# Graph-attention and expert kernel: three group buffers of gathered rows in place of two, SyncE's loads and stores interleaved, and TensorE's three steps of every second pair in reverse order

## The chip, the cores and the metric

One Trainium2 chip, one of its NeuronCores. The metric is the device time in microseconds (us) of one execution of the whole program. Engines are named as in the profile: PE is TensorE's matmul row and PEld its weight load, DVE is VectorE, ACT is ScalarE, POOL is GpSimd, SP is SyncE. SPq is SyncE's own queue of instructions, which here issues nearly all DMA transfers.

## The reference

Two layers of a graph transformer convolution over 3125 nodes and 50000 edges sorted by destination, each with 4 heads of 64 channels, then a layer of 8 experts of which each node takes 2. The edge part is what the change touches:

```python
q = (x @ Wq + bq).reshape(n, H, C)
k = (x @ Wk + bk).reshape(n, H, C)
v = (x @ Wv + bv).reshape(n, H, C)
e = (edge_attr @ We).reshape(-1, H, C)
kj = k[src] + e
vj = v[src] + e
logits = jnp.einsum('ehc,ehc->eh', q[dst], kj) / np.sqrt(C)
m = jax.lax.stop_gradient(jax.ops.segment_max(logits, dst, num_segments=n))
ex = jnp.exp(logits - m[dst])
denom = jax.ops.segment_sum(ex, dst, num_segments=n)
a = ex / (denom[dst] + 1e-16)
agg = jax.ops.segment_sum(vj * a[:, :, None], dst, num_segments=n)
return agg.reshape(n, H * C) + x @ Ws + bs
```

## The kernel before

The program runs: `setup_and_first` (layer norm, the first k, v, q and skip products, and index tables), `edge_pass` 1, `chain_pass` 1 and `node_blocks` "middle" (partial sums joined, the products of layer 2), `edge_pass` 2, `chain_pass` 2, `last_blocks`, `route` and `experts`. The two edge passes run the same code on other weights.

An edge pass works on 440 slots. A slot is one tile of 128 edges against one window of 64 destination nodes. Ten slots are a group (`G = 10`), and a group is five pairs of slots (`PAIRS = 5`); there are 44 groups (`HALVES`). Every engine runs `stages`: one stage for each group `u`, and in it one step for each pair `p`. The order is written out by hand on each engine and is kept in step by semaphores.

A stage overlaps two groups: the first part of group `u` (gather, features, queries, logits) and the last part of group `u - 1` (maxima, weights, sums, store). By engine:

- SP (lines 842 to 874) loads for group `u + 1` the gather indices (`index`, line 205), the rows of node numbers (`rows_of_nodes`, line 200, two DMAs) and the ten feature tiles (`features`, line 210). For each tile it first reads the tile's number into a register (`tile_of`, line 194, a register load with a bound check). Then it issues five stores of partial sums (`store`, line 849): pairs 3 and 4 of group `u - 2` and pairs 0 to 2 of group `u - 1`. It waits on `s_ee` for all joins of group `u - 1` before it starts a stage.
- POOL (line 888) issues two indirect gathers for each pair into `work[par]`, one of two group buffers. It waits until the sums of the same pair two groups earlier are done.
- PE takes, at each pair, three steps in one order: `features` two pairs ahead (line 907, K = 112 rows, all 128 columns), `queries` one pair ahead (lines 919 and 922, two matmuls on 64 rows each, side by side), `sums` one pair behind (line 934, two matmuls on 64 columns each, side by side). Once a stage it turns the logits (`turn_logits`, line 942, "TL" below) and the maxima (`turn_maxima`, line 950, "TM" below). `queries` waits for the product of the pair before it, since there is one `ps_q`; `features` waits for the join two pairs before.
- DVE (lines 1104 to 1128) at each pair: `product` (1055), `join` of the next pair (1044), `logits` (1062); once a stage two scans (1072, 1076), `maxima` (1085, 1087), `turned_hot` (1101) and `windows` (1094).
- ACT (lines 1015 to 1032) at each pair: a copy of the odd query window two pairs ahead (1005), at pair 0 the exponentials (1025), then `weigh` of pair `p` of group `u - 1` (eight activations, 987), then `evacuate`, the copy of the sums of the pair before that (997). The sums of a pair wait for its `weigh`.

"Par" is the group's parity; "even" and "odd" group below mean `u` even and odd. The loop body holds two stages and is run 20 times in a pass. The sums of the last pair of group `u - 1` are taken at pair 0 of stage `u + 1`, and the sums of its pair 0 at pair 1 of stage `u`.

```python
for p in range(PAIRS):
    if has_a and p + 2 < PAIRS:
        features(u, par, half2, p + 2)
    if has_a and p + 1 < PAIRS:
        queries(u, par, p + 1, window_of(te, u, 0, p + 1))
    if has_c and p:
        sums(u - 1, 1 - par, p - 1)
    elif has_c and not early(u, 2):
        sums(u - 2, par, PAIRS - 1)
```

## Time and profile before

| | |
|---|---|
| median of 3 runs | 2314.47 us (2313.47 to 2319.22) |
| the profiled execution | 2311.24 us |
| its span (first to last instruction) | 2309.1 us |
| PE busy | 1974.4 us (86%) |
| DVE busy | 1647.8 us (71%) |
| ACT busy | 1409.6 us (61%) |
| POOL busy | 1234.7 us (53%) |
| mean granted TensorE clock | 0.930 |

The span is one execution of the program, taken by the hardware profiler. Busy time of PE includes time in which a matmul's record is open, so that a busy PE is not PE at its peak. Register, branch, semaphore and DMA-issuing instructions are not counted as busy, so SP has no share in this table. The granted clock is given in parts of full speed: 1.00 is 2.4 GHz and 0.50 is 1.2 GHz. The two edge passes take from about 137 to 906 us and from about 1110 to 1850 us of the span.

### The profile page before, as it was taken

To read this page: it belongs to the slowest core of one execution; us is meant where nothing else is said; L and a number is where in the kernel's file an instruction comes from. 1 tells how busy PE (TensorE), PEld (TensorE's weight loads), DVE (VectorE), ACT (ScalarE), POOL (GpSimd) and SP (SyncE) were. 2 spreads that over 40 slices of the span, in tenths; PEclk is the share of its full clock that TensorE was granted. 3 is DMA by queue.
4 is the path that set the end of the run, shared out by engine and by line. 5 is a ranking of instruction groups with operands and counts; after the bars stand their busy time and mean duration, and the time that the engine had idled before them with its cause. 6 is when DMAs were issued, how large, how long until landed. Compare 5 with 4: busy or idle time off the path is not lost. (4 is left out here: it accounts for less than half of the span.)

```text
span 2309.1 us, 52666 instructions
## 1 busy us (share of the span) xinstructions
PE 1974.4 (86%) x9157; PEld 1205.0 (52%) x9158; DVE 1647.8 (71%) x2878; ACT 1409.6 (61%) x5010; POOL 1234.7 (53%) x1271
## 2 busy tenths in 40 slices
PE   5889999999999995677999999999999842489886
PEld 2356555555655552333565555555565522456664
DVE  7678888887887885586888888888888728622221
ACT  1238887887888885122688888888788826211111
POOL 4256655655665562364666656666565427055554
PEclk9999999999999997699999999999999955599998
DMA  5668888888888884565888888888888666523332
GB/s 172 171 213 253 254 253 251 251 250 250 257 250 247 256 253 140 184 184 146 257 258 258 251 258 249 250 259 252 244 260 255 212 193 155 168 48 52 54 52 36
DMA packets 346240, 476.53 MB, mean 206 GB/s; under 512 B 66943, under 2 KB 279399, under 8 KB 346186
## 3 DMA queue, kind: packets, MB, share of 16 engines
q0 software_dynamic: 87648, 237.00, 38.1%
q1 hardware_dynamic: 257726, 238.12, 32.7%
q10 hardware_dynamic: 812, 0.83, 0.1%
q8 instruction: 17, 0.28, 0.0%
q14 instruction: 37, 0.30, 0.0%
HBM read 399.50 MB, written 94.38 MB: 214 GB/s over the span
## 5 line engine op out<-in xcount | busy, mean ns | idle before, releaser
L888 POOL DMA_INDIRECT e_work<-kv_table,e_si x880 | 899.9, 1023 | 597.3 <-PE e_ps_s L934 324.8
L907 PE MATMUL e_ps_e<-e_we,e_ft 112*128 112x256 f32 x3520 | 886.3, 395 | 63.3 <-DMA e_ft<-in_ft 37.0
L987 ACT ACTIVATE e_work<-e_work 128x64 f32<-128x64 f32 x3520 | 888.4, 335 | 11.3
L907 PEld LDWEIGHTS e_ps_e<-e_we,e_ft 112*128 112x128 f32 x3520 | 639.2, 191 | 285.6 <-issue 148.0
L1044 DVE TENSOR_TENSOR e_work<-e_work,e_ps_e 128x1024 f32<-128x1024 f32 x440 | 533.9, 1213 | 44.4 <-DMA e_work<-kv_table,e_si 42.9
L1055 DVE TENSOR_TENSOR e_prod<-e_work,e_ps_q 128x512 f32<-128x512 f32 x440 | 297.9, 677 | 95.1 <-issue 93.8
L919 PE MATMUL e_ps_q<-q,e_hotT 64*128 x880 | 306.7, 429 | 15.5 <-issue 13.4
L1005 ACT COPY e_q_odd<-q 64x256 f32 x440 | 176.8, 402 | 220.6 <-issue 190.2
L934 PE MATMUL e_ps_s<-e_work,e_seg 128*64 128x264 f32 x1760 | 300.3, 420 | 11.7 <-issue 11.7
L922 PE MATMUL e_ps_q<-e_q_odd,e_hotT 64*128 64x256 f32 x880 | 306.9, 429 | 0.0
L1062 DVE TENSOR_REDUCE e_lg<-e_prod 128x8 f32<-128x512 f32 x440 | 299.3, 680 | 3.0
L919 PEld LDWEIGHTS e_ps_q<-q,e_hotT 64*128 64x128 f32 x880 | 129.8, 185 | 160.5 <-issue 160.5
L997 ACT COPY e_res<-e_ps_s 128x264 f32<-128x264 f32 x440 | 161.4, 367 | 64.9 <-PE e_ps_s L934 64.1
L934 PEld LDWEIGHTS e_ps_s<-e_work,e_seg 128*64 128x64 f32 x1760 | 88.7, 137 | 162.1 <-issue 158.0
L1821 ACT ACTIVATE x_hid<-x_ps_t 128x512 f32<-128x512 f32 x57 | 34.0, 597 | 213.4 <-PE x_ps_t L1780 210.0
L1733 POOL DMA_INDIRECT out<-x_y,x_rows x57 | 90.4, 1586 | 102.2 <-DMA out<-x_y,x_rows 66.8
L1844 DVE TENSOR_TENSOR x_pre<-x_ps_h,b 128x512 f32<-128x512 f32 x57 | 39.4, 691 | 145.3 <-PE x_ps_h L1770 145.3
L922 PEld LDWEIGHTS e_ps_q<-e_q_odd,e_hotT 64*128 64x128 f32 x880 | 129.8, 185 | 0.0
L1770 PE MATMUL x_ps_h<-w,x_zT 128*128 x228 | 113.2, 619 | 15.9 <-ACT x_zT L1815 11.7
L1101 DVE TENSOR_SCALAR e_hotT<-e_drow,own_n 128x640 f32<-128x640 bf16 x88 | 49.2, 559 | 93.9 <-DMA e_drow<-local_dst 86.6
L1790 PE MATMUL x_ps_y<-w,x_hid 128*128 x456 | 107.8, 379 | 0.8 <-ACT x_hid L1821 0.8
L1790 PEld LDWEIGHTS x_ps_y<-w,x_hid 128*128 128x128 f32 x456 | 86.6, 190 | 36.6 <-issue 27.8
(259 smaller groups left out, 1668.1 us busy)
## 6 DMA issues: line engine op xcount, KB each, us to landing
e_ft<-in_ft SPq DMA_DIRECT2D x880, 112.0 KB
partials<-e_res SPq DMA_DIRECT2D x440, 132.0 KB
e_drow<-local_dst SPq DMA_DIRECT2D x176, 80.0 KB
e_work<-kv_table,e_si POOLq DMA_INDIRECT x880
kv_table<-first_outs SPq DMA_DIRECT2D x25, 256.0 KB
kv_table<-middle_outs SPq DMA_DIRECT2D x25, 256.0 KB
w<-in_w1x SPq DMA_DIRECT2D x8, 512.0 KB, 10.3
w<-in_w2x SPq DMA_DIRECT2D x8, 512.0 KB, 9.6
```

Source lines behind the costliest of these rows:

```text
L888: nc.gpsimd.indirect_dma_start(work[:, par, i, p, KAT:SLOT], None, tables["kv"], bass.IndirectOffsetOnAxis(si[:, par, g:g + 1], 0), bounds ...
L907: mm = nc.tensor.matmul(ps_e[:, pair_slot(par, p), i], ft[:, par, i, p, c], we[:, c], start=(c == 0), stop=(c == 1))
L919: nc.tensor.matmul(ps_q[:, 0, 0:D], hotT[half_rows(0), par, p], k["q"][half_rows(0), ds(window, 1)].rearrange("p o d -> p (o d)"), start=T ...
L922: mm = nc.tensor.matmul(ps_q[:, 1, 0:D], hotT[half_rows(1), par, p], q_odd[half_rows(1), p], start=True, stop=True)
L934: mm = nc.tensor.matmul(ps_s[i * WIN:(i + 1) * WIN, pair_slot(par, p), 0:ROW], seg[:, par, i * PAIRS + p], work[:, par, i, p, 0:ROW], star ...
L987: mul = nc.scalar.activation(row[:, h * HW:h * HW + C], row[:, VAT + h * C:VAT + (h + 1) * C], ACT.Copy, scale=row[:, h * HW + C:(h + 1) * ...
L997: nc.scalar.copy(res[:, par, p], ps_s[:, pair_slot(par, p), 0:ROW]).then_inc(s_res, 1)
L1005: nc.scalar.copy(q_odd[half_rows(1), p], k["q"][half_rows(1), ds(window, 1)].rearrange("p o d -> p (o d)")).then_inc(s_odd, 1)
L1044: nc.vector.tensor_tensor(rows, rows, ps_e[:, pair_slot(par, p), :, None, :].to_broadcast([P, 2, 2, D]), ALU.add).then_inc(s_ee, 1)
L1055: nc.vector.tensor_tensor(prod[:, pair_slot(par, p)], work[:, par, :, p, KAT:VAT], ps_q[:, :, 0:D], ALU.mult).then_inc(s_prod, 1)
L1062: nc.vector.tensor_reduce(own, prod[:, pair_slot(par, p)].rearrange("p t (h c) -> p t h c", h=H), AX.X, ALU.add).then_inc(s_lg, 1)
L1790: mm = nc.tensor.matmul(ps_y[:, s, 0:D], hid[:, s, c * P:(c + 1) * P], k["w2"][:, ds(e, 1), c].rearrange("p o d -> p (o d)"), start=(c == ...
```

## The change

- `work`, the index buffer `si` and the gather semaphores have `RING = 3` group buffers; POOL waits for the sums three groups back.
- SP loads index and node rows two groups ahead. The node rows are one DMA, and the two tile numbers of a pair are read with one register load and without a bound check. Features and stores alternate pair by pair, so a store that waits for its sums stands ahead of the later features.
- PE reverses its three steps where the pair's PSUM slot is 1, so that two `sums` and then two `features` follow each other. TM and TL move with them, and window numbers are read earlier.
- DVE takes the product of pair 0 ahead of the scans in even groups.
- The loop body is six stages in place of two, run 6 times in a pass. By the listed order, with repeats counted, it is 457 instructions on ACT (175 before), 655 on PE (249) and 304 on SP (167).
- `tri` and `ones` are made after the edge passes (POOL, in `last_blocks`), and `chain_mask` is bf16. The first three groups in place of two gather every row.

```diff
+RING = 3
-        k = {"ident": keep("ident", [P, P]), "tri": keep("tri", [P, P]), "ones": keep("ones", [P, P]),
+        k = {"ident": keep("ident", [P, P]),
-             "chain_mask": keep("chain_mask", [CR, CH, T]), "chain_new": keep("chain_new", [H, T]),
+             "chain_mask": keep("chain_mask", [CR, CH, T], BF16), "chain_new": keep("chain_new", [H, T]),
...
-    def tile_of(self, sp, u, i, p):
-        col = self.column(u, i, p)
-        col = slice(col, col + 1) if isinstance(u, int) else ds(col, 1)
-        return sp.value_load(self.k["slots"][0:1, 0, col], min_val=0, max_val=T - 1)
+    def tiles_of(self, u, p):
+
+        return self.nc.values_load_multi_w_load_instructions(
+            self.k["slots"][0:1, 0, self.columns(u)].rearrange("o (i q) -> o i q", i=2)[:, :, p],
+            engines=(mybir.EngineType.SP,), min_val=0, max_val=T - 1,
...
     def rows_of_nodes(self, sp, u, par):
-        for i in range(2):
...
+        rows = self.tables["local"][self.columns(u)].rearrange("(i q) e -> i (q e)", i=2)
+        sp.dma_start(self.drow[:, par].rearrange("p q e -> p (q e)"),
+                     rows[:, None].to_broadcast([2, WIN, PAIRS * P])).then_inc(self.s_dr[par], 16)
...
-        FIRST_SKIP = 2 * G // SC
+        FIRST_SKIP = RING * G // SC
...
-        work = sb("work", [P, 2, 2, PAIRS, SLOT])
+        work = sb("work", [P, RING, 2, PAIRS, SLOT])
...
-            with eng.Fori(1, HALVES // 2 - 1) as i:
-                stage(i * 2 + 1, 1, i, True, True)
-                stage(i * 2 + 2, 0, i + 1, True, True)
+            LOOPS = (HALVES - RING) // (2 * RING)
+            for u in range(RING):
+                stage(u, u % 2, u // 2, u % RING, u // RING, True, u > 0)
+            with eng.Fori(0, LOOPS) as it:
+                for u in range(RING, 3 * RING):
+                    stage(it * (2 * RING) + u, u % 2, it * RING + u // 2, u % RING, it * 2 + u // RING, True, True)
...
-            def stage(u, par, half2, has_a, has_c):
+            def stage(u, par, half2, ring, third, has_a, has_c):
                 if has_c:
-
                     sp.wait_ge(s_ee, u * PAIRS)
-                if has_a and not is_last(u):
-                    load_next(u, par)
-                if has_c and not early(u, 2):
-                    for p in range(PAIRS - 2, PAIRS):
-                        store(u - 2, par, p)
-                if has_c:
-                    for p in range(PAIRS - 2):
-                        store(u - 1, 1 - par, p)
...
+                if not isinstance(u, int) or u + 2 < HALVES:
+                    loads.index(sp, u + 2, behind(ring, 1))
+                    sp.wait_ge(s_hotT, u + 1)
+                    loads.rows_of_nodes(sp, u + 2, par)
                 for p in range(PAIRS):
-                    loads.features(sp, u + 1, 1 - par, p)
+                    if has_a and not is_last(u):
+                        loads.features(sp, u + 1, 1 - par, p)
+                    if has_c and p:
+                        store(u - 1, 1 - par, p - 1)
+                    elif has_c and not early(u, 2):
+                        store(u - 2, par, PAIRS - 1)
...
+                    if not early(u, RING):
+
+                        wait_alone(pool, s_sum, u * PAIRS + (p + 1 - RING * PAIRS), s_ppassed)
...
+                    if pair_slot(par, p) == 0:
+                        features_ahead(u, par, half2, p, has_a)
+                        window = window_ahead(u, p, has_a)
+                        if has_a and p + 1 == PAIRS:
+                            turn_logits(u, par)
+                        if has_c and p == 0:
+                            turn_maxima(u)
+                        queries_ahead(u, par, p, has_a, window)
+                        if p + 1 < PAIRS:
+                            window = window_ahead(u, p + 1, has_a)
+                        sums_behind(u, par, ring, p, has_c)
+                    else:
+                        sums_behind(u, par, ring, p, has_c)
+                        if has_c and p == 0:
+                            turn_maxima(u)
+                        queries_ahead(u, par, p, has_a, window)
+                        features_ahead(u, par, half2, p, has_a)
+                        if has_a and p + 1 == PAIRS:
+                            turn_logits(u, par)
...
                 if has_a:
-                    join(u, par, half2, 0)
+                    join(u, par, ring, third, 0)
+                if has_a and par == 0:
+                    product(u, par, ring, 0)
                 if has_c:
                     scan(u, False)
                     scan(u, True)
-                if has_a:
-                    product(u, par, 0)
+                if has_a and par == 1:
+                    product(u, par, ring, 0)
...
+            nc.gpsimd.memset(k["ones"][:], 1.0).then_inc(s_ones, 1)
+            pool.wait_ge(s_ones, 1)
+            nc.gpsimd.affine_select(out=k["tri"][:], in_=k["ones"][:], compare_op=ALU.is_ge, fill=0.0,
+                                    base=0, pattern=[[1, P]], channel_multiplier=-1)
```

How the order of instructions stands, at the places that the prediction speaks of. PE before, in the loop of an edge pass, from the first `features` of a group to the next ones (`e_ps_e` is features, `e_ps_q` queries, `e_ps_s` sums, `slots` the register load of a window number):

```order
L907 MATMUL e_ps_e<-e_we,e_ft 128x256 x4
L837 ISA
L837 TENSOR_LOAD slots
L837 ISA x2
L81 REGISTER_ALU
L919 ISA
L919 MATMUL e_ps_q<-q,e_hotT 128x256
L922 MATMUL e_ps_q<-e_q_odd,e_hotT 128x256
L930 ISA
L932 REGISTER_ALU
L934 MATMUL e_ps_s<-e_work,e_seg 64x264 x2
L907 MATMUL e_ps_e<-e_we,e_ft 128x256 x4
```

PE of the changed kernel, in the loop, at the start of an even group. The eight `features` of two pairs, with TL between them, stand just ahead of these rows (`e_ps_m` is TM):

```order
L953 MATMUL e_ps_m<-ident,e_mT 128x40
L82 REGISTER_ALU
L922 ISA
L922 MATMUL e_ps_q<-q,e_hotT 128x256
L925 MATMUL e_ps_q<-e_q_odd,e_hotT 128x256
L840 ISA
L840 TENSOR_LOAD slots
L933 REGISTER_ALU
L937 MATMUL e_ps_s<-e_work,e_seg 64x264 x2
L935 REGISTER_ALU
L937 MATMUL e_ps_s<-e_work,e_seg 64x264 x2
```

The turned maxima of the group, one pair of queries, and then the sums of two pairs: the second `e_ps_s` row is pair 0 of the group whose maxima have just been turned. Before, a pair of features, a pair of queries, the sums of the older group, a second pair of features and a second pair of queries stood between TM and those sums.

SP before, in the loop, from the index load of a group:

```order
L205 DMA e_si<-src_col 128x10
L200 ISA
L200 DMA e_drow<-local_dst 64x640
L200 ISA
L200 DMA e_drow<-local_dst 64x640
L194 REGISTER_ALU
L194 TENSOR_LOAD slots
L194 ISA x2
L210 ISA
L210 DMA e_ft<-in_ft 112x256
```

SP of the changed kernel, in the loop, the same place:

```order
L209 DMA e_si<-src_col 128x10
L864 REGISTER_ALU
L205 ISA
L205 DMA e_drow<-local_dst 128x1x640
L198 ISA
L198 TENSOR_LOAD slots
L213 ISA
L213 DMA e_ft<-in_ft 112x256
L213 ISA
L213 DMA e_ft<-in_ft 112x256
L851 ISA
L854 ISA
L854 DMA partials<-e_res 128x264
```

One DMA of node rows in place of two, one register load for two feature DMAs, and the first store behind the first two feature DMAs.

## Rows read from the trace of the kernel before

**Rows 1.** Windows, first edge pass: busy us of each engine (x instructions), clock, DMA share.

```profile
220.00:870.00 650.00, 619.56 (x3111) 378.05 (x3109) 540.28 (x795) 527.06 (x1939) 389.42 (x379) 0.99 0.85 252
```

**Rows 2.** Line 942, PE, once a group: first pass, second, first three groups.

```profile
L942 PE MATMUL e_ps_l<-ident,e_lg x44: 269/274/391, 158.5 to 891.1; 128*40 128x128 f32 x44
...
L942 PE MATMUL e_ps_l<-ident,e_lg x44: 269/274/375, 1112.3 to 1840.0; 128*40 128x128 f32 x44
...
L942 PE MATMUL e_ps_l<-ident,e_lg x3: 269/274/274, 158.5 to 190.5; 128*40 128x128 f32 x3
```

**Rows 3.** Line 205, SP, loop of pass 1: duration ns, first and last start.

```profile
L205 SPq DMA_DIRECT2D e_si<-src_col x37: 555/556/559, 225.9 to 844.9; - x37
```

**Rows 4.** Timeline of SP, one group: start us, us, instructions.

```profile
501.10 0.56 SPq L205 DMA_DIRECT2D e_si<-src_col  x1
501.86 1.16 SPq L200 DMA_DIRECT2D e_drow<-local_dst  x2
503.87 10.86 SPq L210 DMA_DIRECT2D e_ft<-in_ft  x10
515.03 2.94 SPq L849 DMA_DIRECT2D partials<-e_res  x5
518.19 0.56 SPq L205 DMA_DIRECT2D e_si<-src_col  x1
```

**Rows 5.** Timeline of PE: one pair, features to the next features.

```profile
501.68 1.99 PE L907 MATMUL e_ps_e<-e_we,e_ft 112*128 112x256 f32 x8
...
503.60 0.48 PE L919 MATMUL e_ps_q<-q,e_hotT 64*128 x1
...
503.92 0.38 PE L919 MATMUL e_ps_q<-q,e_hotT 64*128 x1
...
504.23 0.67 PE L934 MATMUL e_ps_s<-e_work,e_seg 128*64 128x264 f32 x4
504.83 0.48 PE L907 MATMUL e_ps_e<-e_we,e_ft 112*128 112x256 f32 x1
```

**Rows 6.** Timeline: from the turned maxima to the weighing of pair 0.

```profile
515.47 0.22 PE L950 MATMUL e_ps_m<-ident,e_mT 40*128 40x40 f32 x1
...
515.62 1.99 PE L907 MATMUL e_ps_e<-e_we,e_ft 112*128 112x256 f32 x8
...
515.98 0.18 DVE L1087 TENSOR_TENSOR e_work<-e_ps_m,last_col 128x40 f32<-128x40 f32 x1
...
516.83 0.28 ACT L1025 ACTIVATE e_work<-e_diff 128x40 f32<-128x40 f32 x1
517.15 2.02 ACT L987 ACTIVATE e_work<-e_work 128x64 f32<-128x64 f32 x8
```

**Rows 7.** Windows, columns as in rows 1: stretches with PE idle, one at half clock.

```profile
525.20:528.60 3.40, 1.45 (x7) 1.30 (x8) 3.40 (x6) 2.80 (x11) 2.44 (x3) 1.00 0.66 196
528.60:535.40 6.80, 6.80 (x20) 3.67 (x18) 4.28 (x5) 2.80 (x10) 3.88 (x4) 0.50 0.77 205
1446.80:1450.20 3.40, 1.88 (x12) 0.73 (x10) 2.25 (x4) 2.15 (x9) 2.35 (x3) 1.00 0.98 301
1303.50:1306.90 3.40, 2.00 (x12) 0.93 (x11) 2.43 (x4) 2.86 (x12) 1.53 (x2) 1.00 0.63 198
317.00:320.40 3.40, 2.30 (x14) 1.40 (x14) 2.76 (x4) 2.86 (x12) 2.32 (x3) 1.00 0.87 249
```

**Rows 8.** The page, DMA queues that carry code: packets, MB, share.

```profile
q8 instruction: 17, 0.28, 0.0%
q14 instruction: 37, 0.30, 0.0%
```

**Rows 9.** Timeline: last store of pass 1, first work of the next program.

```profile
905.98 0.33 SPq L849 DMA_DIRECT2D partials<-e_res  x1
909.71 0.50 PEld L1180 LDWEIGHTS c_ps_r<-cum,down 128*128 128x128 f32 x2 [5.03 <-issue]
```

More of the change, by code:

```diff
@@ L836, in window_of @@
             col = slice(col, col + 1) if isinstance(u, int) else ds(col, 1)
-            return eng.value_load(k["slots"][0:1, 1, col], min_val=0, max_val=NW - 1)
+            return nc.values_load_multi_w_load_instructions(
+                k["slots"][0:1, 1, col], engines=(eng,), min_val=0, max_val=NW - 1,
+                skip_runtime_bounds_check_because="a slot less its tile is at least 0 and below NW by slot_rows")[1][0]
         def group(ap, u):
@@ new lines, in window_ahead, with features_ahead @@
+            def window_ahead(u, p, has_a):
+                if has_a and p + 1 < PAIRS:
+                    return window_of(mybir.EngineType.PE, u, 0, p + 1)
+                if has_a and not is_last(u):
+                    return window_of(mybir.EngineType.PE, u + 1, 0, 0)
+            def features_ahead(u, par, half2, p, has_a):
+                if has_a and p + 2 < PAIRS:
+                    features(u, par, half2, p + 2)
+                elif has_a and not is_last(u):
+                    features(u + 1, 1 - par, half2 + par, p + 2 - PAIRS)
@@ new lines, in queries_ahead, with sums_behind @@
+            def queries_ahead(u, par, p, has_a, window):
+                if has_a and p + 1 < PAIRS:
+                    queries(u, par, p + 1, window)
+                elif has_a and not is_last(u):
+                    queries(u + 1, 1 - par, 0, window)
+            def sums_behind(u, par, ring, p, has_c):
+                if has_c and p:
+                    sums(u - 1, 1 - par, behind(ring, 1), p - 1)
+                elif has_c and not early(u, 2):
+                    sums(u - 2, par, behind(ring, 2), PAIRS - 1)
```

132 lines of the change are left out of this document (54 added, 78 removed).

## The prediction

> **What bounds the kernel now.** I begin with the windows of the two edge passes, since they are 1480 of the 2309 us. PE is busy for 619.56 of 650 us there, DVE for 540, ACT for 527, POOL for 389, and the DMA engines have a share of 0.85 [rows 1]. On this view PE looks like the bound. The rate of groups says otherwise. Line 942 runs once a group, 44 times a pass: (891.1 - 158.5) / 43 = 17.04 us a group in pass 1 and (1840.0 - 1112.3) / 43 = 16.92 in pass 2, 16.98 on average over 86 intervals. Yet the first three take (190.5 - 158.5) / 2 = 16.0 us each [rows 2]. So PE's own work, in its own order, needs 16.0, and something else takes the last 1.0 us.
>
> The timeline of SP shows it. Between the index load at 501.10 and the next at 518.19 SP has no wait: 0.76 us to the node rows, 2.01 to the first feature tile, 11.16 for ten tiles up to the first store, and 3.16 for five stores, 17.09 in all [rows 4]. In the loop of pass 1 it keeps this up for 36 groups, (844.9 - 225.9) / 36 = 17.19 us each [rows 3]. SP is the bound: its instructions, not their bytes. The features come late, and PE, which could go faster, waits for them in small pieces. One such wait shows as PE busy for only 1.45 of 3.40 us [rows 7].
>
> **SP's stage, part by part.** Index: stays, 0.76. Node rows: one DMA in place of two, about 0.6 off the 2.01, so 1.4. Features: a tile costs 1.12 us (11.16 / 10), and one register load now serves two. A pair costs between 1.12 (as if only the first tile counted) and 2.24 (nothing saved); five pairs cost 5.6 to 11.2. Stores: 3.2 as before. The sum is 11.0 to 16.6 us. I take about 13, since two of the three parts of a tile (the load, the check, the DMA) are shared or gone. Either end is under 17.09, so SP stops being the clockwork. What is queued behind the new waits: a store now stands ahead of the features of the next pair, and waits for its sums. Those features are needed by PE four or more pairs later, over 12 us at 3.15 us a pair, so I cost it at nothing. The cover is that distance; if it went, PE would wait at its features again, as in the window of 1.45. The third buffer lets POOL gather a group earlier. POOL has 389 of 650 us busy and is not the bound, so it gives nothing by itself.
>
> **PE's order.** One pair takes 504.83 - 501.68 = 3.15 us [rows 5]. Eight feature passes run 1.99, the last of them 0.38, so it starts at 503.29. The first interval after a change of kind is 0.32 (503.60 to 503.92), the six others are (1.61 - 0.32) / 6 = 0.215, and the interval from the last pass to another kind is 0.31 (503.29 to 503.60). Where two blocks of one kind meet, 0.31 + 0.32 becomes 2 x 0.215: 0.20 saved. Reversing every second pair makes one such meeting a pair (sums-sums or features-features), hence 1.0 us a group. For sums I have no such meeting in the trace, and bound the saving between 0 and 0.2, with the features' value taken: the group's saving is 0.5 to 1.0. TM and TL beside other neighbours: 0.15 either way (515.47 to 515.62, rows 6), taken as 0. PE's work is then 16.0 - 1.0 = 15.0 us a group.
>
> **The wait that the new order brings.** In an even group PE now has TM, one pair of queries, the sums of the older group's last pair, and at once the sums of pair 0, as the order shows. Those need a chain: TM starts at 515.47; the last maxima end at 515.98 + 0.18 = 516.16; the exponentials need 0.32 to the first weighing (516.83 to 517.15); weighing pair 0 takes 2.02 [rows 6]. That is 0.69 + 0.32 + 2.02 = 3.03 us from TM. PE's work in between is 0.15 + 0.63 (503.60 to 504.23) + 0.60 (504.23 to 504.83) = 1.38, less 0.05 to 0.1 for the meeting, 1.3. So PE stands 1.7 us in each even group. Before, two pairs of features and a second pair of queries covered it. In an odd group features cover it still; there the queries of pair 1 follow TM at once and wait for a product that DVE takes after the scans. Its price lies between 0 and 0.69 (the maxima's leg above); I take 0.4, as DVE is busy for 83% of the time.
>
> Two groups take 2 x 15.0 + 1.7 + 0.4 = 32.1 us, 16.05 each.
>
> **The clock.** PE standing idle has cost more than itself here. After the window with 1.45 us busy of 3.40 the granted clock was 0.50 for 6.8 us, and also after one with 1.88; it stayed at 1.00 after four with 2.00 to 2.30 busy, of which the first and last are shown [rows 7]. Of seven such stretches in the loops three were followed by 1.2 GHz, the shortest for 3.4 us. At half clock PE does half the work, so 3.4 us cost 1.7. Until now this was covered by SP's pace; without that it is paid. With 1.7 us idle the new wait lies among these cases: 3/7 x 1.7 = 0.73 an even group, 0.37 a group. So 16.05 + 0.37 = 16.42.
>
> **The rest.** Setup loses a memset and a select on POOL, which return beside the gathers of the last blocks; the bf16 mask is made while PE waits for rows. Between -1 and +1 us, taken as 0. The three first groups gather every row, in a stretch where POOL has room: 0. The DMA share of 0.85 would rise to 0.85 x 17.1 / 16.4 = 0.89, still under one, with the third buffer behind it: 0.
>
> **Sum.** 86 x (16.98 - 16.42) = 48 us off. The profiled execution took 2311.24 (span 2309.1) and would become 2263; the median of the runs shown stands 3.2 us above it, so 2314.5 - 48 = 2266. About 0.3%, 7 us, is what a measurement of this kernel can tell from no change.
>
> **Rivals.**
> 1. *The clock does not fall.* The idle time of the new wait, counted from the end of PE's records, may be nearer to 1.5 than to 1.7, and stretches with 1.4 idle kept full clock [rows 7]. Then 16.05: 80 us off, 2234. Chance 0.23.
> 2. *No wait at TM.* If the maxima were ready earlier, PE's 15.0 to 15.2 would stand: 86 x 1.8 = 155 off, 2160. Against it stands the chain, each link of which is a row. Chance 0.06.
> 3. *Slower: half clock after every new wait.* Place: the sums of pair 0 in even groups. Two groups had 33.96; they have 32.1 now, so the turning point is 1.86 us lost in an even group, 3.7 us at half clock. With a mean of 3.4 and 6.8, 5.1 us, it is 2.55 lost, 34.65 for two, 17.3 a group: 29 slower, 2343. For it: the one dip of 6.8. Against: after that dip PE had stood 2 us. Chance 0.10. With 3.4 us each time it is 16.9 and 2308, no change: 0.07.
> 4. *The jump back of the loop.* Code is loaded 54 times in all [rows 8], so the loops of two stages aren't loaded again. A loop of six may be. Entering new code after a pass takes 909.71 - 905.98 = 3.73 us at most [rows 9], the last store's landing in it. Five jumps in each of two passes give 37 us if PE has to wait for each, and 2303 with the rest as forecast; some of it is likely hidden. Chance 0.09. The Trainium skill, Runtime: NRT & Kernel Launch, section Instruction fetch mechanics, says that an engine holds 512 instructions (PE 2048) in pages of 16 KiB, and that a jump to a page no longer held stalls. By that rule PE's loop stays and ACT's, by its count near the limit, may not; no row here shows such a jump.
> 5. *The change doesn't do what it says*: the joint register load is as slow as two, SP stays near 17, and nothing moves: 2314. The order, with one load for two DMAs and no check, speaks against it. Chance 0.03.
>
> **How the numbers follow.** The forecast has 0.42. Faster: 0.42 + 0.23 + 0.06 + 0.09 = 0.80; no change: 0.07 + 0.03 = 0.10; slower 0.10. The range goes from 2225 (below rival 1) to 2310 (rival 4 and the mild form of 3); it leaves out rivals 2 and 3. It also takes in a saving of 0.5 in place of 1.0 on PE, 43 us more: 2309.
>
> **What would show it.** Right: line 942's spacing falls to about 16.4, alternating near 15.5 and 17.3; SP shows gaps ahead of its stores; PE idles 1.5 to 1.9 us at the sums of pair 0 in even groups, released by ACT's weighing; two feature blocks run as sixteen passes at 0.215. The clock row has more stretches of 0.50 inside the passes than the three of now. Wrong: SP's index loads still 17 us apart without a gap (rival 5); no idle time of over 1 us at the sums (rival 2); pages of code loaded throughout the passes, and one group in six longer (rival 4). The prediction as a whole is wrong if the groups are spaced under 15.7 or over 16.9 us.

## The result, and the profile after

| | before | changed |
|---|---|---|
| median | 2316.84 us (4 runs beside it) | 2515.51 us (2507.10 to 2524.22, 4 runs) |
| span of the profiled execution | 2309.1 us | 2512.1 us |
| mean granted TensorE clock | 0.930 | 0.899 |

The ratio is 1.0858, with a 95% interval of 1.0817 to 1.0900: 199 us slower, where 2266 us was forecast. Of the kernels below, e2_all_but_reverse had one execution of four in a slower state (2566.51 us), and its median leaves that one out. From the page of the changed kernel, the busy row and the queues that carry code:

```profile
PE 1999.3 (80%) x9157; PEld 1276.6 (51%) x9158; DVE 1653.9 (66%) x2878; ACT 1411.3 (56%) x5010; POOL 1227.5 (49%) x1271
...
q14 instruction: 168, 1.38, 0.2%
q8 instruction: 29, 0.48, 0.1%
```

TL (now line 945), once a group, first and second pass; then the windows of both passes (columns as in rows 1):

```profile
L945 PE MATMUL e_ps_l<-ident,e_lg x44: 268/274/276, 165.6 to 975.5; 128*40 128x128 f32 x44
L945 PE MATMUL e_ps_l<-ident,e_lg x44: 269/275/276, 1206.3 to 2040.6; 128*40 128x128 f32 x44
```

```profile
220.00:970.00 750.00, 646.30 (x3248) 421.98 (x3246) 567.99 (x832) 550.80 (x2021) 390.43 (x386) 0.96 0.81 225
1260.00:2030.00 770.00, 656.62 (x3231) 427.09 (x3228) 565.44 (x829) 547.15 (x2007) 388.08 (x386) 0.93 0.78 219
```

A group now takes (975.5 - 165.6) / 43 = 18.84 us and (2040.6 - 1206.3) / 43 = 19.40, against 17.04 and 16.92 [rows 2]: 86 groups of 2.14 us more are 184 of the 199. PE, DVE and ACT have within 1.3% the busy time of before over the whole run, and PE is now idle for 14 to 15% of the passes. Code is loaded 197 times in place of 54 [rows 8], and all through the passes: in the kernel before no load of code starts between 224 and 880 us. SP's timeline, one group:

```profile
395.17 0.84 SPq L213 DMA_DIRECT2D e_ft<-in_ft  x2
396.27 0.38 SPq L854 DMA_DIRECT2D partials<-e_res  x1
397.45 0.83 SPq L213 DMA_DIRECT2D e_ft<-in_ft  x2
398.70 0.37 SPq L854 DMA_DIRECT2D partials<-e_res  x1
...
402.76 0.84 SPq L213 DMA_DIRECT2D e_ft<-in_ft  x2
407.92 0.38 SPq L854 DMA_DIRECT2D partials<-e_res  x1
409.37 0.83 SPq L213 DMA_DIRECT2D e_ft<-in_ft  x2
410.52 0.37 SPq L854 DMA_DIRECT2D partials<-e_res  x1
411.13 0.54 SPq L209 DMA_DIRECT2D e_si<-src_col  x1
411.88 0.64 SPq L205 DMA_DIRECT2D e_drow<-local_dst  x1
```

SP is no longer the clockwork of [rows 4]: it stands over 4 us ahead of the store at 407.92. PE's timeline shows who waits now (the bracket is idle time ahead and what ended it):

```profile
399.40 1.99 PE L910 MATMUL e_ps_e<-e_we,e_ft 112*128 112x256 f32 x8
403.73 1.99 PE L910 MATMUL e_ps_e<-e_we,e_ft 112*128 112x256 f32 x8 [2.33 <-DMA e_ft<-in_ft]
...
435.17 0.47 PE L922 MATMUL e_ps_q<-q,e_hotT 64*128 x1 [0.38 <-ACT e_q_odd L1034]
437.37 0.67 PE L937 MATMUL e_ps_s<-e_work,e_seg 128*64 128x264 f32 x4 [1.49 <-ACT e_work L1016]
440.02 0.90 PE L937 MATMUL e_ps_s<-e_work,e_seg 128*64 128x264 f32 x4 [1.99 <-ACT e_work L1016]
```

At 403.73 the second of two joined blocks of features waits 2.33 us for a tile, and it is by this row a DMA that is late. At 437 and 440 PE waits twice for weighed rows. The reason stands on ACT, where the loop jumps back:

```profile
434.48 0.40 ACT L1034 COPY e_q_odd<-q 64x256 f32 x1 [4.64 <-issue]
```

ACT does nothing for 4.64 us, with nothing to wait for but its own instructions.

For the account below I split PE's time in a pass by the start times of its blocks. Each change of block (features to queries and so on) has a shortest interval; their sum is PE's own work, and what goes beyond is waiting or half clock. The first row moves by 0.1 to 0.2 us with the way in which the shortest interval is taken. Worked out from the trace in this way, us a group, pass 1 / pass 2:

```
                         before         changed
PE's own work            15.86 / 15.86  15.31 / 15.31
between two sums             -           1.17 / 1.08
between two features         -           0.82 / 0.90
sums to queries              -           0.37 / 0.37
sums to features          0.57 / 0.58      -
loss by half clock        0.12 / 0.05    0.75 / 1.17
```

So there are four questions: late DMAs, the joined sums, the half clock, and the jumps.

### The profile page after: what moved, and what is told of

Read it like the earlier page. It is cut to its first block and busy times, and to the rows that moved or that the text cites. A ratio compares the mean times of both kernels' runs of the same rounds, so it can differ in the third digit from the quotient of the medians.

```text
span 2512.1 us, 46884 instructions
## 1 busy us (share of the span) xinstructions
PE 1999.3 (80%) x9157; PEld 1276.6 (51%) x9158; DVE 1653.9 (66%) x2878; ACT 1411.3 (56%) x5010; POOL 1227.5 (49%) x1271
## 5 line engine op out<-in xcount | busy, mean ns | idle before, releaser
L891 POOL DMA_INDIRECT e_work<-kv_table,e_si x880 | 888.6, 1010 | 772.2 <-PE e_ps_s L937 537.4
L910 PE MATMUL e_ps_e<-e_we,e_ft 112*128 112x256 f32 x3520 | 898.1, 409 | 91.6 <-DMA e_ft<-in_ft 64.9
L910 PEld LDWEIGHTS e_ps_e<-e_we,e_ft 112*128 112x128 f32 x3520 | 687.9, 203 | 283.4 <-issue 114.7
L937 PE MATMUL e_ps_s<-e_work,e_seg 128*64 128x264 f32 x1760 | 275.0, 420 | 117.5 <-issue 63.1
L922 PE MATMUL e_ps_q<-q,e_hotT 64*128 x880 | 318.5, 443 | 60.9 <-issue 41.1
L925 PE MATMUL e_ps_q<-e_q_odd,e_hotT 64*128 64x256 f32 x880 | 319.7, 445 | 0.0
L937 PEld LDWEIGHTS e_ps_s<-e_work,e_seg 128*64 128x64 f32 x1760 | 105.7, 141 | 256.6 <-issue 210.9
L1806 PE MATMUL x_ps_h<-w,x_zT 128*128 x228 | 114.6, 626 | 15.5 <-ACT x_zT L1851 11.0
L742 PE MATMUL first_out<-first_w,first_zT 128*128 128x512 f32 x200 | 94.9, 620 | 0.0
```

Of the source, the lines that this page charges most:

```text
L891: nc.gpsimd.indirect_dma_start(work[:, ring, i, p, KAT:SLOT], None, tables["kv"], bass.IndirectOffsetOnAxis(si[:, ring, g:g + 1], 0), boun ...
L910: mm = nc.tensor.matmul(ps_e[:, pair_slot(par, p), i], ft[:, par, i, p, c], we[:, c], start=(c == 0), stop=(c == 1))
L922: nc.tensor.matmul(ps_q[:, 0, 0:D], hotT[half_rows(0), par, p], k["q"][half_rows(0), ds(window, 1)].rearrange("p o d -> p (o d)"), start=T ...
L925: mm = nc.tensor.matmul(ps_q[:, 1, 0:D], hotT[half_rows(1), par, p], q_odd[half_rows(1), p], start=True, stop=True)
L937: mm = nc.tensor.matmul(ps_s[i * WIN:(i + 1) * WIN, pair_slot(par, p), 0:ROW], seg[:, par, i * PAIRS + p], work[:, ring, i, p, 0:ROW], sta ...
```

## The experiments

Each kernel had 4 executions beside 7 of the kernel before on the same chip (its median: 2316.48 for the first four, 2315.99, 2317.20 and 2315.38 for the later groups, each group of kernels on another chip). A ratio is to the kernel before.

| kernel | median us | ratio, interval |
|---|---|---|
| e1_reverse_alone | 2329.79 | 1.0075, 1.0046 to 1.0103 |
| e2_all_but_reverse | 2530.92 | 1.0918, 1.0870 to 1.0966 |
| e3_six_stage_loop | 2357.08 | 1.0179, 1.0159 to 1.0198 |
| e4_cheap_sp | 2377.34 | 1.0278, 1.0244 to 1.0312 |
| e6_joint_load | 2266.11 | 0.9780, 0.9760 to 0.9799 |
| e7_one_row_dma | 2361.73 | 1.0192, 1.0167 to 1.0218 |
| e8_cheap_and_interleaved | 2582.49 | 1.1186, 1.1116 to 1.1255 |
| e10_three_buffers_held_to_two | 2510.52 | 1.0828, 1.0801 to 1.0854 |
| e11_changed_two_row_dmas | 2395.84 | 1.0335, 1.0309 to 1.0362 |
| e12_and_stores_last | 2380.63 | 1.0273, 1.0244 to 1.0303 |
| e13_joint_load_reversed | 2336.79 | 1.0077, 1.0052 to 1.0103 |
| e14_joint_load_inner_reversed | 2291.76 | 0.9888, 0.9862 to 0.9915 |
| e15_one_dma_one_source | 2262.90 | 0.9773, 0.9757 to 0.9789 |
| e16_mended_changed_old_order | 2268.79 | 0.9789, 0.9773 to 0.9805 |
| e17_joint_load_six_stages | 2270.31 | 0.9801, 0.9785 to 0.9817 |

### First four: one part each

**The reversed order alone**, in the kernel before. PE's stage and DVE's product as in the change:

```diff
+                    if pair_slot(par, p) == 0:
+                        features_ahead(u, par, half2, p, has_a)
...
+                        sums_behind(u, par, p, has_c)
+                    else:
+                        sums_behind(u, par, p, has_c)
...
+                        features_ahead(u, par, half2, p, has_a)
```

> The kernel before with only the reversed order of PE (and the product of pair 0 ahead of the scans on DVE in even groups); two buffers, two-stage loop and SP as before. Theory A (the order of PE costs the time: the wait at the sums of pair 0, the short waits at the queries after two sums, and the half clock behind them): PE needs 15.3 us of work a group, plus about 0.9 + 0.4 + 0.2 of waits and 0.7 to 1.2 of half clock, 17.5 to 18.0 a group against 16.98, so 2360 to 2405 us. Theory B (SP's new order and the jump of the long loop cost it): SP still paces the groups at 17.2, PE has room, 2310 to 2325 us.

Measured: 13 us slower, 5 above the range of theory B and 30 below that of A; 17.21 and 17.06 us a group. PE's own work fell from 15.86 to 15.31 and 1.27 came between the sums. SP still set the pace (its index loads stand 17.1 and 17.3 us apart in turn, as before), so neither showed much.

**The change with PE's and DVE's order of before:**

```diff
-                    if pair_slot(par, p) == 0:
...
+                for p in range(PAIRS):
+                    features_ahead(u, par, half2, p, has_a)
+                    window = window_ahead(u, p, has_a)
...
+                    queries_ahead(u, par, p, has_a, window)
+                    sums_behind(u, par, ring, p, has_c)
```

> The changed kernel with PE's three steps (and DVE's product of pair 0) in the order of before; three buffers, six-stage loop and the interleaved SP stay. Theory A: PE is back at 16.0 us a group, no wait at the sums of pair 0, few stretches of half clock: 16.2 to 16.8 a group, 2250 to 2300 us. Theory B: the late features and the jump stay, over 2400 us, and the half clock stays with them.

Measured: 2530.92, 15 us slower than the changed kernel, with runs of the two that overlap. Taking the reversed order out of the changed kernel gives nothing back; something else had already taken more than the reversed order could.

**Six stages in the loop**, in the kernel before:

```diff
-            with eng.Fori(1, HALVES // 2 - 1) as i:
-                stage(i * 2 + 1, 1, i, True, True)
-                stage(i * 2 + 2, 0, i + 1, True, True)
+            with eng.Fori(0, 6) as i:
+                for u in range(3, 9):
+                    stage(i * 6 + u, u % 2, i * 3 + u // 2, True, True)
```

> The kernel before with a loop body of six stages in place of two, nothing else. If a jump back to code that is no longer held costs each engine 3 us or more, SP, which paces the groups and has no slack, loses 3 to 3.6 us at each of 10 jumps: 2340 to 2355 us, and pages of code are loaded all through the passes. Theory B in its strong form (the jumps alone make most of the 200 us): 2450 or more. If it costs nothing: 2312 to 2318.

Measured: 41 us slower, just above the 2340 to 2355, code loaded 216 times. Spread over ten jumps that is 4.1 us each; in the first pass the five groups in which the loop jumps take 19.6 to 21.6 us.

**SP's cheap loads**, in the kernel before: joint register load, no check, one DMA of node rows.

```diff
-            t = self.tile_of(sp, u, i, p)
+        for i, t in enumerate(self.tiles_of(u, p)):
...
-            sp.dma_start(self.drow[i * WIN:(i + 1) * WIN, par], rows[None].to_broadcast([WIN, PAIRS, P])
...
+        sp.dma_start(self.drow[:, par].rearrange("p q e -> p (q e)"),
+                     rows[:, None].to_broadcast([2, WIN, PAIRS * P])).then_inc(self.s_dr[par], 16)
```

> The kernel before with one register load for the two tile numbers of a pair, no bound check there, and one DMA for the node rows; order of work, two buffers and two-stage loop as before. If SP's instructions pace the kernel before (the reading of the prediction): SP needs about 13 to 14 us a group, PE's 16.0 shows, 16.05 to 16.3 a group, 2235 to 2262 us. If PE or the DMA engines pace it: 2305 to 2320.

Measured: 61 us **slower**, though SP now issued ten tiles in 7.25 us in place of 10.86 and stood idle ahead of its stores. Neither of my two ranges held: the part that should have brought the gain lost by itself.

### Which of the two cheap loads

**The joint register load alone, and the single DMA alone** (the two halves of the diff above):

> The kernel before with the joint register load of two tile numbers alone; the node rows stay two DMAs. The kernel before took 2316.48 us, both edits of SP's loads together 2377.34. Theory D (bunching: ten feature tiles issued in 7.2 us in place of 10.9 compete with the gathers, whose rows then land late, and DVE's joins wait for them): nearly the whole loss comes back, 2360 to 2380, with the joins waiting for gathered rows some 80 us in pass 1. Theory E (the single DMA of 160 KB of node rows is what harms): within 7 us of the kernel before, or faster than it by up to 60, since SP's issue is shorter.

> The kernel before with one DMA of node rows in place of two; the register loads stay as they were. Theory D: 2310 to 2325, a small difference, SP's stage shorter by 0.6 us a group and the ten tiles still spread over 10.9 us. Theory E: 2360 or more, with hotT waiting longer for the node rows and gathers late.

Measured: the joint load alone is 50 us **faster**; the single DMA alone is 46 slower, and beside the joint load it costs 2377.34 - 2266.11 = 111 us. The bunched feature loads (theory D) are innocent: SP's timeline in e6_joint_load has the same 7.27 us for ten tiles.

```profile
503.27 0.55 SPq L209 DMA_DIRECT2D e_si<-src_col  x1
504.03 1.16 SPq L204 DMA_DIRECT2D e_drow<-local_dst  x2
505.95 7.27 SPq L213 DMA_DIRECT2D e_ft<-in_ft  x10
513.48 5.32 SPq L852 DMA_DIRECT2D partials<-e_res  x5
519.45 0.55 SPq L209 DMA_DIRECT2D e_si<-src_col  x1
```

What the single DMA does is seen in the waits. Wait view, 220 to 870 us (total, times, longest), first e6_joint_load, then e4_cheap_sp:

```profile
DVE e_work L1047 <- DMA e_work<-kv_table,e_si: 19.6, 49, 1.0
```

```profile
DVE e_work L1045 <- DMA e_work<-kv_table,e_si: 81.3, 50, 2.6
DVE e_hotT L1102 <- DMA e_drow<-local_dst: 6.6, 9, 2.2
```

It is not the node rows that come late (6.6 us), it is the gathered rows: 81.3 us. In e7_one_row_dma the same two waits are 16.6 and 64.1 us, in the kernel before 44.6 and 11.6; so the node rows were not waited for longer, as I had expected under theory E, and the gathers were. The packets tell why. All the node rows' packets of 1280 bytes between 230 and 860 us, worked out from the records of the trace; a burst is one group's 128 packets:

```
kernel                    DMAs a group          burst, median us   most packets at once, median
before                    2 of [64, 640]             2.41                  10
e6_joint_load             2 of [64, 640]             2.15                  11
e7_one_row_dma            1 of [2, 64, 640]          5.32                   4
e4_cheap_sp               1 of [2, 64, 640]          5.48                   4
changed                   1 of [2, 64, 640]          5.26                   4
e11 (below)               2 of [64, 640]             2.68                  10
e15 (below)               1 of [128, 640]            2.62                  10
```

The same bytes and packets take 5.3 us out of each group, with few of them under way at once. While they run, the gathers of e4_cheap_sp move 83 KB a us, and 152 in the rest of the pass; all queues together move 179 and 271 GB/s (worked out from the packets' records). In e6_joint_load the gathers move 113 and 146 KB a us, but its bursts are less than half as long. My reading is that the node rows sit on few of the DMA engines, that the gathers' packets there queue behind them, that a gather is complete only when its last packet has landed, and that DVE's join, then PE, wait for that. The records don't name a packet's engine, so this chain is argued; that the gathers slow down in just those stretches is measured. On average the DMA share is no higher: 0.81 in the window of the changed kernel, 0.85 in [rows 1].

**One DMA whose outermost dimension is not 2.** The lower 64 partitions get the upper half's node rows, so a part of the result is changed; packets and bytes are the same. The edit, against e4_cheap_sp:

```diff
-        sp.dma_start(self.drow[:, par].rearrange("p q e -> p (q e)"),
-                     rows[:, None].to_broadcast([2, WIN, PAIRS * P])).then_inc(self.s_dr[par], 16)
+        sp.dma_start(self.drow[:, par], rows[None].to_broadcast([P, PAIRS, P])).then_inc(self.s_dr[par], 16)
```

> The kernel before with the joint load (2266.11 with two DMAs of node rows, 2377.34 with the one of [2, 64, 640]), and with one DMA whose source is one block of five rows repeated to all 128 partitions, [128, 5, 128]; the lower 64 partitions so get the upper half's node rows, a part of the computation that is changed. Same 128 packets of 1280 bytes. Theory G1 (a DMA whose outermost dimension is 2 is put on few DMA engines): the packets run 10 at a time again within 2 to 3 us and the time is 2250 to 2275. Theory G2 (one DMA of 128 rows is spread worse than two of 64, whatever its shape): 4 at a time, 5.3 us, and 2360 to 2385.

Measured: 2262.90, and ten packets at once again. One DMA of 128 rows is as good as two of 64; the shape [2, 64, 640] is the fault. The Trainium skill, DMA: Bandwidth & Descriptors, section Why a DMA increments its semaphore by 16 and not by 1, has the rule: the number of DMA engines is the largest number up to 16 that divides the slowest dimension (over 1) of both sides, here 2. By it each of two engines would carry 64 of the 128 packets, and those of [64, 640] and [128, 640] go over 16. The trace agrees in kind, with 4 packets at once against 10; it does not record which engine a packet used, so the number 2 itself is not shown. The prediction did not use this rule, which spoke against the change.

### Stores between the features, and the third buffer

**In the kernel before with the cheap loads:**

```diff
+                for p in range(PAIRS):
+                    if has_a and not is_last(u):
+                        loads.features(sp, u + 1, 1 - par, p)
+                    if has_c and p:
+                        store(u - 1, 1 - par, p - 1)
+                    elif has_c and not early(u, 2):
+                        store(u - 2, par, PAIRS - 1)
```

> The kernel before with the cheap loads (2377.34 alone) and with features and stores alternating in the order of the changed kernel, two group buffers and the loop of two stages. If the waiting stores in front of later features are what delays the features (theory F), this is slower than 2377 by 20 us or more, with PE waiting for feature tiles about 0.8 us a group as in the changed kernel. If interleaving only spreads the feature loads again (theory D), the time falls below 2377, towards 2320.

Measured: 2582.49, 205 us slower than e4_cheap_sp. That is what theory F asked for in size, but not by its wait, which was for feature tiles. By my reading a late store holds back the index and node rows of the next stage, which here are loaded only one group ahead: in the same stretch DVE waits for node rows.

```profile
DVE e_hotT L1097 <- DMA e_drow<-local_dst: 113.1, 33, 6.0
```

This is not the loss of the changed kernel, whose loads lie two groups ahead. By this reading it shows what that lead protects from.

**The changed kernel with the third buffer held to two:**

```diff
-                    if not early(u, RING):
...
-                        wait_alone(pool, s_sum, u * PAIRS + (p + 1 - RING * PAIRS), s_ppassed)
+                    if not early(u, 2):
...
+                        wait_alone(pool, s_sum, u * PAIRS + (p + 1 - 2 * PAIRS), s_ppassed)
```

> The changed kernel (2515.51) with one edit: POOL waits for the sums of the same pair two groups back, as before, in place of three, so the third buffer holds nothing early. Theory D2 (the third buffer lets gathers of 4 KB rows run ahead and crowd the features): faster than the changed kernel by 30 to 80 us, features landing sooner, PE's waits for feature tiles near zero. If the third buffer does no harm: within 7 us of 2515, or slower by up to 30 because gathers come later.

Measured: 2510.52, the same as 2515.51 within their runs. In the changed kernel the third buffer does nothing, in either direction.

### Mending the changed kernel, one part after the other

**Two DMAs of node rows again** (the old `rows_of_nodes`), **then the stores behind the features too:**

```diff
+                if has_a and not is_last(u):
+                    for p in range(PAIRS):
+                        loads.features(sp, u + 1, 1 - par, p)
+                if has_c and not early(u, 2):
+                    for p in range(PAIRS - 2, PAIRS):
+                        store(u - 2, par, p)
+                if has_c:
+                    for p in range(PAIRS - 2):
+                        store(u - 1, 1 - par, p)
```

> The changed kernel (2515.51) with its one DMA of node rows put back to the two of before; all else kept. In the kernel before with the joint load, the single DMA cost 111 us (2377.34 against 2266.11); its packets run at most 4 at a time over 5.3 us, those of the two DMAs 10 at a time over 2.2 us. Theory G (the single DMA sits on few DMA engines and holds up the gathers queued on them): 2400 to 2470. Theory F (the stores in front of the features carry nearly all): 2500 or more.

> The changed kernel with two DMAs of node rows and SP's stores behind all ten features again, with the same five stores a stage as before; three buffers, loads of indices and node rows two groups ahead, the six-stage loop and PE's reversed order stay. If G and F together are the loss: 2266 for the joint load, 41 for the jumps, 0 to 13 for the reversed order, so 2305 to 2330. If it stays over 2360, a third cause is open (the wait on hotT ahead of the node rows, or the code jumps being dearer on longer stages).

Measured: 2395.84 and 2380.63. The single DMA is 120 of the 199 us (4 us more than the range of theory G allowed). It works here by another wait than in e4_cheap_sp: with three buffers the gathers are in time, and the feature tiles come late. In the changed kernel, 220 to 970 us:

```profile
PE e_ps_e L910 <- DMA e_ft<-in_ft: 29.7, 18, 3.0
```

In e11_changed_two_row_dmas this wait is 0.5 us in all, and most of the 0.82 and 0.90 us a group between two features is gone. The stores in front of the features are 15 us. The second kernel stayed over the 2360 at which I had said a third cause is open. That was the order of PE:

**The last one with the old order of PE and DVE** (the edit of e2_all_but_reverse):

> The changed kernel with two DMAs of node rows and the stores last (2380.63), and with PE's and DVE's order of before. What stays of the change is the joint load, the third buffer, the loads two groups ahead and the six-stage loop. If the reversed order costs what it did beside the joint load alone (2336.79 - 2266.11 = 71): 2300 to 2315, that is the 2266 of the joint load and 41 for the jumps, and the third buffer and the longer lead give and cost nothing. If the third buffer helps: under 2295. If something else of it harms: over 2325.

Measured: 2268.79, that is 112 us for the reversed order. The start-to-start times of TL make it plain (worked out from the trace, us; a jump every sixth group):

```
pass 1
e16, old order    ... 17.4 16.1 16.1 16.1 16.1 16.1 17.2 16.1 16.1 16.1 16.1 16.1 ...
e12, reversed     ... 21.8 16.2 17.6 16.1 17.6 16.1 21.9 16.2 17.6 16.1 17.6 16.1 ...
pass 2
e16, old order    ... 21.7 16.1 16.1 16.1 16.1 16.1 21.8 16.1 16.1 16.1 16.1 16.1 ...
e12, reversed     ... 25.1 16.2 17.6 16.1 17.6 16.1 25.1 16.2 17.6 16.1 17.6 17.7 ...
```

In six groups the reversed order has three waits of 1.5 us, 4.5; over 86 / 6 = 14.3 sixes they are 64 us. A jump costs it 4.2 us in place of 1.0 in pass 1, and 7.4 in place of 6.2 in pass 2, 22 us over ten jumps. That is 86 of the 100 us by which the passes of the two profiled executions differ (112 by the medians); the rest stands in odd groups of 17.6 to 17.9 us in place of 16.1. The loss by half clock is also larger, 0.34 and 0.60 us a group against 0.01 and 0.38, 24 us by this account, part of it inside the waits and jumps.

Below 2295 I had said that the third buffer helps. Between the jumps it looks so: there a group of e16 takes 16.06 us in both passes on average, and one of e17_joint_load_six_stages, which has neither the third buffer nor the longer lead, 16.39 and 16.35. So the buffer, the lead or both give 0.3 us a group (no run tells them apart), and the jumps of pass 2 take as much back: over all groups e16 has 16.18 and 16.79 us, e17 16.51 and 16.49. At those five jumps ACT stands for 5.3 to 7.0 us, DVE for 4.5 to 4.6 as well, PE waits, and the only five stretches at half clock in that pass, 6.8 us each, come there:

```profile
1217.41 0.40 ACT L1027 COPY e_q_odd<-q 64x256 f32 x1 [7.00 <-issue]
1218.10 0.47 PE L927 MATMUL e_ps_q<-q,e_hotT 64*128 x1 [2.65 <-ACT e_q_odd L1027]
1226.41 0.69 DVE L1077 TENSOR_TENSOR e_prod<-e_work,e_ps_q 128x512 f32<-128x512 f32 x1 [4.63 <-issue]
```

PE's timeline of e12_and_stores_last has the wait of the reversed order, after TM at 356.28:

```profile
356.28 0.25 PE L958 MATMUL e_ps_m<-ident,e_mT 40*128 40x40 f32 x1
...
357.04 0.67 PE L942 MATMUL e_ps_s<-e_work,e_seg 128*64 128x264 f32 x4
359.34 0.67 PE L942 MATMUL e_ps_s<-e_work,e_seg 128*64 128x264 f32 x4 [1.63 <-issue]
```

and ACT's beside it, with the weighing of pair 0 from 357.23 to 359.25:

```profile
356.91 0.28 ACT L1059 ACTIVATE e_work<-e_diff 128x40 f32<-128x40 f32 x1 [1.94 <-DVE e_work L1121]
357.23 2.02 ACT L1021 ACTIVATE e_work<-e_work 128x64 f32<-128x64 f32 x8
```

The bracket of PE says "issue", but the sums start 0.09 us after the weighing ends.

### The order and the jumps beside the joint load

**The reversed order at every second pair, and at the inner pairs 1 and 3 alone** (`p % 2 == 0` in place of `pair_slot(par, p) == 0`, TM ahead of pair 0 in every group):

> The kernel before with the joint load (2266.11, 16.37 us a group, of which PE's work in its own order is 15.86) and with PE's reversed order. PE's work falls to 15.31 a group; the wait at the sums of pair 0 in even groups adds 1.8 in two groups and the clock 0.1 to 0.4. If the prediction's account of PE holds once nothing else binds: 2240 to 2290. If feature loads or gathers bind below 16.3 us a group: 2280 or more, with PE waiting for them.

> The kernel before with the joint load and with PE's three steps reversed at pairs 1 and 3 of every group only; the turned maxima are still followed by features and queries before the sums of pair 0, 3.15 us of work against the 3.03 of the chain. Four meetings of blocks of one kind a group save 0.4 to 0.45 us and no new wait comes: 15.95 a group, 86 x 0.4 = 34 us less, 2225 to 2245. If the waits behind the queries (product of the pair before) or the DMA engines take it back: 2255 to 2275.

Measured: 2336.79 and 2291.76, 71 and 26 us slower than the joint load without them. The first has no wait for feature tiles, and its gathers are waited for 2.1 us in all, so no load holds it back; yet its groups take 17.09 and 17.21 us. With the slow SP of e1_reverse_alone they take 17.21 and 17.06: the reversed order by itself is as slow as SP was, and relieving SP gives nothing behind it. The second was meant as the version without the wait behind TM, and lies above both ranges given for it. PE's own work was 15.48, yet 0.76 and 0.72 us a group came between two sums and 0.31 between sums and queries. A row of ACT shows the other side: it stands for 0.64 us until PE has taken both pairs of sums, and then begins the next weighing late.

```profile
504.77 1.11 PE L937 MATMUL e_ps_s<-e_work,e_seg 128*64 128x264 f32 x8
505.48 0.38 ACT L1021 COPY e_res<-e_ps_s 128x264 f32<-128x264 f32 x1 [0.64 <-PE e_ps_s L937]
```

ACT weighs one pair each 2.7 us or more (500.09 to 502.82 in the same stretch). Two sums at once ask it for two pairs at once.

**Six stages beside the joint load:**

> The kernel before with the joint load (2266.11) and the loop of six stages in place of two. The jumps cost 41 us in the kernel before (2357.08 against 2316.48), where SP's pace bound. If each jump is a stop of all engines by 3 to 4 us, the price is the same: 2300 to 2312. If PE's slack hid a part before, it is more: up to 2325.

Measured: 2270.31, only 4 us for ten jumps, where they cost 41 in the kernel before; neither of my ranges has it. The stop itself has not gone: ACT stands 3.1 to 4.3 us at each jump of this kernel. In e16_mended_changed_old_order, too, ACT stands at a jump (first row below). In pass 1 PE has blocks in hand, goes on through the stop and waits 1.05 us at the sums of 296.84:

```profile
293.95 0.40 ACT L1027 COPY e_q_odd<-q 64x256 f32 x1 [3.83 <-issue]
```

```profile
292.56 0.67 PE L942 MATMUL e_ps_s<-e_work,e_seg 128*64 128x264 f32 x4
293.16 1.99 PE L915 MATMUL e_ps_e<-e_we,e_ft 112*128 112x256 f32 x8
...
296.84 0.67 PE L942 MATMUL e_ps_s<-e_work,e_seg 128*64 128x264 f32 x4 [1.05 <-ACT e_work L1009]
```

A stop of 3 to 4 us is paid where the engine that stops, or the one that waits on it at once, sets the pace: SP in the kernel before, PE without a margin in the reversed order, and PE again in pass 2 of e16_mended_changed_old_order, where DVE stops as well.

## Why the prediction was wrong

**What bounds the kernel: right.** SP set the pace. e6_joint_load gives SP alone a shorter stage, 0.76 + 1.92 + 7.53 us and five stores, about 13.4 if they took 3.2 as before (503.27, 504.03, 505.95, 513.48; in fact they take 5.3 and more, since SP now waits at them), and groups fall to 16.37. The 13 and "PE, which could go faster" were right. That its 2266.11 us equals my forecast is chance: mine had 0.9 us a group less work for PE and more waiting.

**Node rows, "one DMA in place of two, about 0.6 off the 2.01": the step that failed first.** The issue did get shorter, 0.65 us in place of 1.16. But I costed a DMA by its issue alone and never asked how its bytes are spread. In place of the saving, its packets ran 4 at a time for 5.3 us, and other transfers came late: gathered rows in the kernel before, feature tiles in the changed one. Measured: 111 us beside the joint load, 120 in the changed kernel, the largest term, and with the opposite sign. The share of DMA time that I used (0.89, "still under one") cannot show it, since it is a mean over engines.

**PE's order, "hence 1.0 us a group": wrong in size, and in sign when all is counted.** PE's own work fell by 0.55 (15.86 to 15.31), in the range of 0.5 to 1.0, near its low end; I had taken 1.0. The wait at the sums of pair 0 in even groups was right: 1.7 forecast, 1.63 in the row above. What I left out is that PE would wait at the other joints too: 0.28 to 0.31 us from sums to queries, since a query waits for a product that DVE takes after the query before. Odd groups so took 16.1 us, no less than in the old order, where I had 15.5, and even ones 17.6, where I had 17.3. I bounded the price of each new neighbour by its instructions, and not by what its inputs wait for. As a whole the order costs 13 us where SP hides it, 71 beside the joint load and 112 in the mended changed kernel.

**The clock: the mechanism right, the price too low in the changed kernel.** Forecast 0.37 us a group, found 0.75 and 1.17 there, 0.15 and 0.29 in e13_joint_load_reversed. Every wait that the single DMA and the jumps add also feeds it.

**Jumps, rival 4 (0.09, at most 3.73 us each).** The size was right: 4.1 us each where nothing hides them, 41 us. I gave it as an alternative to the forecast, though its price adds to whatever else happens, and it is no constant: 0.4 us a jump in e17 by the medians (1.0 to 1.2 by its groups), 1.0 in pass 1 of e16 and 6.2 in pass 2. By the 512 instructions of the Trainium skill (Runtime: NRT & Kernel Launch, section Instruction fetch mechanics) alone, SP's loop of 304 would have stayed. In the changed kernel SP stands 2.89 to 4.00 us ahead of the index load at each jump in pass 1, and 0.23 at the other stages of the loop, so the trace doesn't agree that a count under 512 is enough.

**Stores ahead of features, "I cost it at nothing": 15 us.** Most of the loss at the features went with the single DMA, so the cover of 12 us was mostly there; SP's wait of some 4 us at one store, seen above, is the new thing in it. **Third buffer: nothing in the changed kernel, as forecast** (e10); without the single DMA and the reversed order, it and the longer lead together are worth about 0.3 us a group between the jumps.

The parts, taken out in turn: 2316 (before) - 50 (joint load) + 3 (six stages, third buffer and lead, e16) + 112 (reversed order) + 15 (stores between) + 120 (single DMA) = 2516, measured 2515.5. Each is the difference of two neighbours in one chain of kernels, so the sum must close; it says nothing of other orders. Beside the single DMA and the stores in between, the reversed order is worth -15 and not 112 (e2_all_but_reverse).

My cases were alternatives, each with the rest as forecast. The loss came from one cause that was in none of them and from three smaller ones that add. The best of the kernels here are the joint register load alone (2266.11) and the changed kernel with two DMAs of node rows, stores last and the old order (2268.79); they can't be told apart. The 0.38 us a group of half clock in the second pass of the latter, against 0.01 in the first, is that of its five jumps. What stays open is why the same jumps stop ACT longer there, and DVE too.

## What to carry to other kernels

Cost a DMA by its shape as well as by its issue: joining two loads into one whose slowest dimension is 2 can put all bytes on a few DMA engines, and then it is the *other* transfers that come late. Before putting blocks of one kind next to each other, ask for each block what its inputs wait for: producers that deliver one pair each 2.7 us don't deliver two at once. And a stop has no fixed price: ten jumps of the same loop cost 41 us when the engine that sets the pace has no slack and 4 when the others carry work ahead, so a part must be measured beside the parts with which it will run.

## What the runs showed that I had not expected

- One DMA of [2, 64, 640] elements of 2 bytes took 5.3 us from first to last packet, with 4 packets at once; two of [64, 640], or one of [128, 640], took 2.2 to 2.7 with 10 or 11 at once. While the first ran, the gathers of e4_cheap_sp moved 83 KB a us in place of 152.
- At the jump back of a loop of six stages ACT stood for 3.83 us in one kernel and 4.64 in another, and up to 7.00 in the second pass of the first; SP of the changed kernel had gaps of 2.89 to 4.00 us in the first pass, with 304 instructions in its loop.
- With the reversed order a group took 17.09 and 17.21 us (pass 1 and 2) with the quick SP of e13, and 17.21 and 17.06 with the slow one of e1.
- A joint register load of two values without check took ten feature DMAs from 10.86 to 7.27 us of SP's time.
